# Expert gates spread by a DMA broadcast, with two ScalarE results left in PSUM and one subtraction moved to GpSimd

## The diff under test

The gates of a sequence, transposed to one row for each expert, are stored to DRAM and come back by two broadcast DMAs for each two steps, 64 partitions each. The matmul that spread them and its copy by ScalarE are gone, and so is the split of the gates into three bf16 parts. ScalarE's tanh of the logits is written in place in PSUM and read there by VectorE; the first half of the gated output gets its bias and factor 0.5 on ScalarE in place in PSUM, and VectorE forms (tanh + 1) * it in one operation. The gates that are left are subtracted on GpSimd. The logits, the gates and their transposition move from steps 12 and 13 to steps 6 to 8. "..." inside a line of the diff stands for entries that stay.

```diff
-    C_STORE = 4
+    C_STORE, G_STORE = 4, 5
...
-    AT = {..., "logits": 36, ..., "gT": 41}
+    AT = {..., "logits": 18, ..., "gT": 26}
-    AT_DVE = {..., "gates": 40, ...}
+    AT_DVE = {..., "gates": 20, ...}
-    AT_POOL = {"norm": 1, "rest": 35, "sum": 36, "residual": 36}
+    AT_POOL = {"norm": 1, "chosen": 23, "rest": 35, "sum": 36, "residual": 36}
...
-    ORDER = [j for i in range(N) for j in MISC[3 * i] + [f"S{i}"] + MISC[3 * i + 1] + [f"G{i}"] + MISC[3 * i + 2]]
+    ORDER = [j for i in range(N) for j in MISC[3 * i] + [f"S{i}"] + MISC[3 * i + 1] + MISC[3 * i + 2]]
...
-        gT = sb("gT", [STACK, 2, L], bf16)
+        gT = sb("gT", [E, L])
-        Gs = sb("Gs", [P, 4, L])
+        Gs = sb("Gs", [P, 2, 2, L])
...
+        g_dram = nc.dram_tensor("g_rows", (2, E, L), fp32, kind="Internal").ap()
...
@@ SyncE @@
+            def store_g(stage, now, s):
+                wait_emptied(sp, stage, now, "gT")
+                sp.dma_start(g_dram[s.par], gT[:]).then_inc(g_stored, 16)
+            def load_g(s, k):
+                for a in range(P // F):
+                    rows_2 = g_dram[s.par, 4 * k:4 * k + 4].rearrange("(n a) l -> a n l", a=P // F)[a]
+                    sp.dma_start(Gs[a * F:(a + 1) * F, k % 2],
+                                 rows_2.unsqueeze(0).broadcast_to([F, 2, L])).then_inc(g_in[k % 2], 16)
...
             load_c(first_seq, 0)
+            store_g("pro", None, first_seq)
+            sp.wait_ge(g_stored, 16)
+            load_g(first_seq, 0)
...
                     if k == C_STORE and stage != "last":
                         store_c(after(s))
+                    if k == G_STORE and stage != "last":
+                        store_g(stage, s, after(s))
...
                         load_c(after(s), 0)
+                        sp.wait_ge(g_stored, 16 * s.b + 32)
+                    if stage != "first" or k >= 1:
+                        sp.wait_ge(hg_ready, s.b * N + 2 * k)
+                    if k < N // 2 - 1:
+                        load_g(s, k + 1)
+                    else:
+                        load_g(after(s), 0)
...
@@ GpSimd @@
             def gate(stage, now, i, n, ago=0, reused=True):
-                wait_emptied(pool, stage, now, f"G{i}", ago)
+                wait_emptied(pool, stage, now, f"S{i}", ago)
+                if i % 2 == 0:
+                    b = now.b - (1 if ago else 0)
+                    pool.wait_ge(g_in[i // 2 % 2], 32 * (b * (N // 4) + i // 4 + 1))
                 if reused:
                     pool.wait_ge(moe_done, n - 2)
-                nc.gpsimd.tensor_tensor(hg[:, i % 2], relu_s[:, i % 4], Gs[:, i % 4], ALU.mult).then_inc(hg_ready, 1)
+                nc.gpsimd.tensor_tensor(hg[:, i % 2], relu_s[:, i % 4], Gs[:, i // 2 % 2, i % 2],
+                                        ALU.mult).then_inc(hg_ready, 1)
+            def chosen(s):
+                pool.wait_ge(left_ready, s.b + 1)
+                if s is not first_seq:
+                    pool.wait_ge(g_stored, 16 * s.b)
+                nc.gpsimd.tensor_tensor(gtop[:], gates[:, :, 0:E], gates_left[:, :, 0:E],
+                                        ALU.subtract).then_inc(gtop_ready, 1)
...
@@ ScalarE @@
-                nc.scalar.activation(lth[:], ps[:, RING + k, 0:T * E].rearrange("p (j e) -> p j e", j=T), ACT.Tanh,
-                                     scale=0.5).then_inc(emptied[k], 1)
+                nc.scalar.activation(ps[:, RING + k, 0:T * E], ps[:, RING + k, 0:T * E], ACT.Tanh,
+                                     scale=0.5).then_inc(lth_ready, 1)
...
-                to_sbuf(gT[:, s.par], ps[0:STACK, RING + k, 0:L // 2].bitcast(bf16)).then_inc(emptied[k], 1)
+                if s is not first_seq:
+                    act.wait_ge(g_stored, 16 * s.b)
+                to_sbuf(gT[:], ps[0:E, RING + k]).then_inc(emptied[k], 1)
...
+                k = wait_filled(act, stage, now, "g0")
+                nc.scalar.activation(ps[:, RING + k], ps[:, RING + k], ACT.Identity, bias=glb_half[:, 0:1],
+                                     scale=0.5).then_inc(g0_ready, 1)
...
-                    k = wait_filled(act, stage, s, f"G{i}")
-                    to_sbuf(Gs[:, i % 4], ps[:, RING + k]).then_inc(emptied[k], 1)
...
@@ VectorE @@
-                nc.vector.tensor_scalar(gates[:, :, 0:E], lth[:], 0.5, 0.5, ALU.mult, ALU.add)
+                nc.vector.tensor_scalar(gates[:, :, 0:E], ps[:, RING + k, 0:T * E].rearrange("p (j e) -> p j e", j=T),
+                                        0.5, 0.5, ALU.mult, ALU.add).then_inc(emptied[k], 1)
...
-                nc.vector.drain()
-                nc.vector.tensor_tensor(gtop[:], gates[:, :, 0:E], gates_left[:, :, 0:E], ALU.subtract)
-                nc.vector.drain()
-                nc.vector.tensor_copy(g3[:, :, 2 * E:], gtop[:])
-                nc.vector.drain()
-                nc.vector.tensor_tensor(grest[:], gtop[:], g3[:, :, 2 * E:], ALU.subtract)
-                nc.vector.drain()
-                nc.vector.tensor_copy(g3[:, :, E:2 * E], grest[:])
-                nc.vector.drain()
-                nc.vector.tensor_tensor(g3[:, :, 0:E], grest[:], g3[:, :, E:2 * E], ALU.subtract).then_inc(g3_ready, 1)
...
-                wait_emptied(dve, stage, now, "g1")
-                nc.vector.tensor_scalar(th2[:], th2[:], 0.5, 0.5, ALU.mult, ALU.add)
-                nc.vector.drain()
-                k = wait_filled(dve, stage, now, "g0")
-                nc.vector.scalar_tensor_tensor(m2, ps[:, RING + k], glb[:, 0:1], th2[:], ALU.add,
+                dve.wait_ge(g0_ready, s.b + 1)
+                k, _ = ring(stage, now, "g0")
+                nc.vector.scalar_tensor_tensor(m2, th2[:], 1.0, ps[:, RING + k], ALU.add,
                                                ALU.mult).then_inc(emptied[k], 1)
...
@@ VectorE, the first sequence @@
             front_bc("pro", None, first_seq)
+            front_gates("pro", None, first_seq)
             front_round(first_seq)
-            front_gates("pro", None)
...
@@ TensorE @@
-                    last = nc.tensor.matmul(ps[0:STACK, RING + k, j * P // 2:(j + 1) * P // 2].bitcast(bf16), g3[:, j],
-                                            ident16[:], is_transpose=True, start=True, stop=True)
+                    last = turn(ps[0:E, RING + k, j * P:(j + 1) * P], gtop[:, j])
...
-                    k = take(stage, s, f"G{i}")
...
-                    nc.tensor.matmul(ps[:, RING + k], pick_g[:, 2 * i:2 * i + 2].rearrange("p e f -> p (e f)"),
-                                     gT[:, s.par], start=True, stop=True).then_inc(filled[k], 1)
```

More of the change, by code:

```diff
@@ L54, in mamba_moe @@
     assert PAIRS == N and STACK == 3 * E and T * P == L and L == 512
-    AT = {"yT": 5, "m": 22, "glu": 33, "fin": 34, "xT": 7, "logits": 36, "conv0": 11, "conv1": 11, "conv2": 12,
-          "conv3": 12, "xdbl": 25, "dt": 29, "z0": 41, "z1": 43, "gT": 41}
+    AT = {"yT": 5, "m": 22, "glu": 33, "fin": 34, "xT": 7, "logits": 18, "conv0": 11, "conv1": 11, "conv2": 12,
+          "conv3": 12, "xdbl": 25, "dt": 29, "z0": 41, "z1": 43, "gT": 26}
     AT_ACT = {"moe": 5, "xn": 6, "exp": 32, "ln": 34}
-    AT_DVE = {"yz": 4, "glu": 35, "fin": 37, "stats": 1, "xT": 9, "gates": 40, "xc": 16, "bc": 28,
+    AT_DVE = {"yz": 4, "glu": 35, "fin": 37, "stats": 1, "xT": 9, "gates": 20, "xc": 16, "bc": 28,
               "round": 35, "z0": 42, "z1": 44, "dt": 41}
-    AT_POOL = {"norm": 1, "rest": 35, "sum": 36, "residual": 36}
+    AT_POOL = {"norm": 1, "chosen": 23, "rest": 35, "sum": 36, "residual": 36}
     JOBS = {"yT": ["yT0", "yT1"], "m": ["m"], "glu": ["g1", "g0"], "fin": ["fin0", "fin1"], "xT": ["xnT", "xn2T"],
@@ L121, in mamba_moe @@
         ident = sb("ident", [P, P])
-        ident16 = sb("ident16", [P, P], bf16)
         win_tap = hC[:, 3].rearrange("p h (k d) -> p (h k) d", d=D)
@@ L136, in mamba_moe @@
         cb_half = sb("cb_half", [P, H])
-        glb_half = sb("glb_half", [P, 1])
-        pick = sb("pick", [P, BC])
+        glb_half = sb("glb_half", [P, 2])
         pick_2 = sb("pick_2", [P, BC])
         pick_b = sb("pick_b", [STACK, N, P], f32r)
-        pick_g = sb("pick_g", [STACK, E, F], bf16)
         xt = sb("xt", [P, 2, T, D])
@@ L161, in mamba_moe @@
         sz = sb("sz", [P, 2, T, H * P])
-        lth = sb("lth", [P, T, E])
         gates = sb("gates", [P, T, E + TOP])
@@ L166, in mamba_moe @@
         gtop = sb("gtop", [P, T, E])
-        grest = sb("grest", [P, T, E])
-        g3 = sb("g3", [P, T, STACK], bf16)
-        gT = sb("gT", [STACK, 2, L], bf16)
+        gT = sb("gT", [E, L])
         bc2 = sb("bc2", [STACK, 2, L], f32r)
@@ L204, in mamba_moe @@
         c_stored, c_in = sem("c_stored"), [sem("c_in0"), sem("c_in1")]
+        g_stored, g_in = sem("g_stored"), [sem("g_in0"), sem("g_in1")]
         filled = [sem("filled0"), sem("filled1")]
@@ L216, in mamba_moe @@
         mv_ready, rstd_ready, xn_ready, xres_ready = sem("mv_ready"), sem("rstd_ready"), sem("xn_ready"), sem("xres_ready")
```

(70 more changed lines are left out.)

## What the kernel has to compute

```python
xn = layernorm(x)
# Mamba block (xn is normalised once more inside, with ln_g, ln_b)
xp, z = split(xn2 @ in_proj_w.T)                  # 256 channels each
xc = silu(conv4(xp) + conv_b)                     # causal, 4 taps
dt, Bm, Cm = split(xc @ x_proj_w.T)               # 8, 16, 16
dt = softplus(dt @ dt_proj_w.T + dt_proj_b)
h[t] = exp(dt[t] * A) * h[t-1] + dt[t] * xc[t] * Bm[t]    # 256 channels x 16 states
y = (sum over states of h * Cm + xc * D) * silu(z)
g = gelu(y @ out_proj_w.T) @ glu_w.T + glu_b
mamba = g[:, :128] * sigmoid(g[:, 128:]) + xn
# experts: 32 of size 64, the 4 largest gates of each token are kept
gates = sigmoid(xn @ expert_sel.T)
gate_full = gates where among the top 4, else 0
moe = sum over experts e of (relu(xn @ keys[e]) * gate_full[:, e]) @ values[e]
out = x + mamba + moe
```

## The kernel as it stood

| | |
|---|---|
| median of three runs | 1384.74 us (1384.36 to 1386.38) |
| the profiled execution, its own time | 1380.94 us |
| its span | 1379.1 us, about 84 us a sequence |
| granted TensorE clock, mean | 0.926 |
| VectorE busy | 1213.3 us (88%) |
| TensorE matmuls busy | 1203.8 us (87%) |
| GpSimd busy | 1071.6 us (78%) |
| ScalarE busy | 992.3 us (72%) |
| scan, mean of one (line 829) | 2283 ns, 256 times |
| product before the scan (lines 820, 823) | 1227 ns, 256 times |
| product with the C row on GpSimd (line 412) | 2379 ns, 256 times |
| the three operations on grest and g3 after line 657 (lines 659, 661, 663) | 6.5 + 3.6 + 4.7 = 14.8 us in all |
| DMA | 79.30 MB, 17.1% of the 16 engines' time |

### One profiled run, no edit

How to read it: one execution, slowest core, us unless ns; L and a number is a source line. 1 busy time by engine, 2 the same in 40 slices (tenths; PEclk the granted TensorE clock), 3 DMA queues, 4 the chain that set the end, 5 groups by cost and what they waited for, 6 DMA issues and landing times.

```text
span 1379.1 us, 19872 instructions
## 1 busy us (share of the span) xinstructions
PE 1203.8 (87%) x5971; PEld 835.5 (61%) x5971; DVE 1213.3 (88%) x1200; ACT 992.3 (72%) x1676; POOL 1071.6 (78%) x697
## 2 busy tenths in 40 slices
PE   6697988979888897998989989898888979889987
PEld 4465656556565665766556665566656656565654
DVE  5899898989989889888998989899898998888995
ACT  5675867868678685876868678685886858678673
POOL 1687878977788787878878789777887878687795
PEclk9698999999899998989989899998998989899899
DMA  4011111211111111112111112111111111121121
GB/s 121 23 71 43 49 68 55 71 54 52 56 61 54 54 62 61 46 54 69 62 46 54 61 54 69 53 56 52 61 54 53 62 61 46 54 68 62 42 73 31
DMA packets 40697, 79.30 MB, mean 57 GB/s; under 512 B 5114, under 2 KB 23490, under 8 KB 40642
## 3 DMA queue, kind: packets, MB, share of 16 engines
q1 hardware_dynamic: 40642, 78.75, 17.1%
HBM read 74.02 MB, written 4.72 MB: 57 GB/s over the span
## 4 chain that ended last, share of the span: by engine, by line
DVE 38%; PE 31%; issue 13%; ACT 12%; DVEq 5%; POOL 1%; ACTq 1%; POOLq 0%
DVE h L829 19%; PE ps L857 7%; PE ps L885 7%; PE ps L977 5%; PE ps L844 5%; DVE ps L820 5%; DVE ps L823 3%; DVE gtop L655 2%; PE ps L986 2%; PE ps L934 2%; ACT dA L554 2%; DVEq L645 1%; DVEq L696 1%; PE ps L1083 1%; ACT xn L434 1%
## 5 line engine op out<-in xcount | busy, mean ns | idle before, releaser
L412 POOL TENSOR_TENSOR hC<-h,Cs 128x1024 f32<-128x1024 f32 x256 | 609.0, 2379 | 181.9 <-DVE h L829 94.1
L829 DVE TENSOR_TENSOR_SCAN h<-dA,ps 128x1024 f32<-128x1024 f32 x256 | 584.5, 2283 | 22.8 <-DVE ps L820 0.5
L554 ACT ACTIVATE dA<-dt,a_neg 128x511 f32<-128x511 f32 x512 | 340.1, 715 | 37.5 <-DVE h L829 24.4
L371 POOL TENSOR_TENSOR hg<-relu_s,Gs 128x512 f32<-128x512 f32 x256 | 327.4, 1279 | 48.0 <-ACT Gs L422 48.0
L844 PE MATMUL ps<-ident,hC 128*128 128x128 f32 x2062 | 287.0, 285 | 10.1 <-DVE hC L734 7.1
L977 PE MATMUL ps<-hg,val_sb 128*128 128x512 f32 x512 | 284.6, 640 | 1.3 <-POOL hg L371 1.3
L844 PEld LDWEIGHTS ps<-ident,hC 128*128 128x128 f32 x2062 | 254.6, 147 | 40.3 <-issue 16.1
L857 PE MATMUL ps<-xnT,key_t 128*128 128x512 f32 x768 | 261.2, 451 | 10.9 <-DVE sz L674 9.7
L422 ACT ACTIVATE Gs<-ps 128x512 f32<-128x512 f32 x256 | 153.1, 598 | 123.2 <-PE ps L1083 121.3
L606 ACT ACTIVATE relu_s<-ps 128x512 f32<-128x512 f32 x256 | 152.0, 594 | 101.5 <-PE ps L857 100.1
L986 PE MATMUL ps<-bc,pick_b 96*128 96x512 f32 x256 | 146.0, 570 | 76.0 <-DVE h L829 75.9
(11 more groups left out here) (123 smaller groups left out, 1323.6 us busy)
## 6 DMA issues: line engine op xcount, KB each, us to landing
Cs<-c_rows SPq DMA_DIRECT2D x128, 512.0 KB, 3.5
xt<-in_L_attn_x_dram SPq DMA_DIRECT2D x16, 256.0 KB, 4.1
out_dram<-outb SPq DMA_DIRECT2D x16, 256.0 KB, 2.3
c_rows<-rows SPq DMA_DIRECT2D x16, 32.0 KB, 1.6
hC<-in_L_attn_in_proj_w_dram SPq DMA_DIRECT2D x1, 256.0 KB, 3.0
hC<-n_L_attn_out_proj_w_dram SPq DMA_DIRECT2D x1, 128.0 KB
hC<-in_L_attn_glu_w_dram SPq DMA_DIRECT2D x1, 128.0 KB
relu_s<-in_L_attn_x_proj_w_dram SPq DMA_DIRECT2D x1, 40.0 KB
```

Of the source, the lines that this page charges most:

```text
L371: nc.gpsimd.tensor_tensor(hg[:, i % 2], relu_s[:, i % 4], Gs[:, i % 4], ALU.mult).then_inc(hg_ready, 1)
L412: nc.gpsimd.tensor_tensor(hC[:, i % 4], h[:, i % 2], c_row, ALU.mult).then_inc(hc_ready, 1)
L554: last = nc.scalar.activation(dA[:, i % 2, hh, 1:L], dt[:, s.par, hh, 1:L], ACT.Exp, scale=a_neg[:, hh, i:i + 1])
L829: nc.vector.tensor_tensor_scan(h[:, i % 2].rearrange("p h t -> p (h t)"), dA[:, i % 2].rearrange("p h t -> p (h t)"), ps[:, low:low + 2].r ...
```

## Expected

No single engine was taken to hold a sequence; the chain ran mostly over VectorE and TensorE. Gains of 70 + 20 + 15 = 105 us, less 20 and 5, left 80: 1305 us, range 1272 to 1345.

## Measured

The edit saved 3.2% of the run time.

| | before | after |
|---|---|---|
| median of the timed runs | 1385.56 us (4 runs) | 1341.2 us (4 runs, 1336.09 to 1344.92) |
| ratio | | 0.9684, 95% interval 0.9656 to 0.9712 |
| span of the profiled execution | 1379.1 us | 1342.9 us |
| VectorE busy | 1213.3 us | 1182.3 us |
| TensorE matmuls busy | 1203.8 us | 1136.3 us |

What follows compares the result with a forecast made beforehand.

Steps and rivals of the forecast that it cites:

- VectorE's six operations: gtop subtraction, first cast, three small operations behind it, tanh scaling: 76 us removed from VectorE, 70 on the chain.
- The share of one of the six, 2% of the chain: The subtraction that makes gtop: alone 2% of the chain, so nearly all the removed VectorE work was taken as on it.
- GpSimd's 3.7 us a step and the moved logits: In plain steps, GpSimd's 2.38 + 1.28 us and the transferred logits set more steps: 20 us given back.
- the gains ahead of them: Sum before losses: 70 us from VectorE, 20 from TensorE, about 15 from waits for gates and copies; 105 us.
- TensorE's and ScalarE's part: Gate spreading: a fifth of 102 us of matmuls on the chain, 20 us; waits for gates and copies, about 15.
- the doubled broadcasts: Another 512 KB each two steps, asked for over 11 us ahead, 3.5 us landing for the same size: should be hidden.
- the way to a slower kernel that the prediction named: Broadcasts delay C rows and gates, GpSimd waits 0.5 us in 256 steps: 128 us lost, about 1408 us; slower: chance 0.06.
- the first sequence pays 5 us: In the first sequence, the store and load of the gates cost 5 us, given back from the gain.

## Review

### Why the prediction was right in direction and too large in size

The kernel went from 1385.6 to 1341.2 us. **The cause is the relief of VectorE**: with the gates still spread by matmul and copy and at their old places, it gave 38 us (1349.2 against 1386.8). The spread of the gates by DMA, with VectorE's work kept, gave 10 us (1377.0 against 1386.8). The move of the logits and gates gave nothing: with it undone the changed kernel took 1341.2 us too. These parts add up to the measured 44 us within their intervals. But each is worth something else beside the others. All eight combinations were timed (median us; the kernel before took 1384.4 to 1386.8 beside them). In the two relieved kernels with the matmul spread the gates are rounded once to bf16 instead of going as three parts, and the two with the DMA spread where VectorE keeps its work have ScalarE's results in PSUM as in the change.

| | matmul spread, old places | matmul spread, new places | DMA spread, old places | DMA spread, new places |
|---|---|---|---|---|
| VectorE keeps its work | 1385.6 | 1433.1 | 1377.0 | 1407.5 |
| VectorE relieved | 1349.2 | 1363.5 | 1341.2 | 1341.2 |

*That VectorE's six operations take 76 us, of which 70 lie on the path.* In the kernel that this was read from, with the gates at their old places, it was 38 (36 with the DMA spread). The share of one of the six, 2% of the chain, was carried over to all. It is 66 to 70 at the new places, but there the move has first cost 30 to 48. Two things were missed. First, most of the 76 us was not VectorE's own work. The subtraction to gtop took 1830 ns, the last subtraction of the split, of the same shape, 292; the first cast took 1047 ns and the second, of the same size, 227; the scaling of the tanh 970 ns in the mean and 0.40 us where GpSimd didn't hold it. The short ones, from the kernel before, and the scaling when VectorE's work was put back into the changed kernel:

```profile
L663 DVE TENSOR_TENSOR g<-grest,g 128x128 bf16<-128x128 f32 x16 | 4.7, 292 | 1.2
L661 DVE CAST g<-grest 128x128 bf16<-128x128 f32 x16 | 3.6, 227 | 1.2
```

```profile
L752 DVE TENSOR_SCALAR th<-th 128x512 f32<-128x512 f32 x16 | 6.4, 403 | 8.1 <-ACT th L547 8.1
```

At these short times the six operations are 16 x (0.29 + 0.23 + 0.29 + 0.23 + 0.29 + 0.40) = 28 us, and the other 48 us were waits for GpSimd's instruction in progress. Waits of this kind come and go with what else is changed. In the changed kernel dt, dtu (dt times xc), the rounding of exp and xc, four operations that read SBUF alone, are 58 us longer without a change to them, and VectorE's busy time is only 31 us less. 22 of the 58 are dt's and come with the move (2820 ns, and 1442 with the move undone), and xc is longer by the DMA spread (2371 ns with the spread alone). Second, when VectorE is freed another engine holds the path. With the relief alone VectorE was busy 64.5 us less (1148.8 against 1213.3), but the kernel gained 38: VectorE stood idle 34 us more, and TensorE's share of the chain went from 31% to 55%, VectorE's from 38% to 16%.

The Trainium skill, in SBUF — State Buffer, section "SBUF: two separate sides", says that VectorE and GpSimd share one pair of ports as an exclusive lock, held for a whole instruction, and that it concerns VectorE's operations in a two-port mode or, against a GpSimd operation that reads SBUF, with two inputs in SBUF. The traces agree as far as they go: dt, dtu and xc, with two inputs in SBUF, waited, while the scan and the products with an input in PSUM kept their 2283 to 2285 and 1226 to 1228 ns in every run. The rounding and the casts, with one input, waited too; whether they ran in a two-port mode, the trace doesn't tell.

*That 20 us are given back because GpSimd's 3.7 us a step and the moved logits set more steps.* The direction was right, and no run gives this term a size of its own. The moved places cost 48 us when made alone, 30 with the DMA spread, 14 with the relief and nothing with both. That GpSimd's work is waited for shows in the kernel in which GpSimd was held back while dt and dtu ran: they fell from 2820 and 2072 ns to 1250 and 1281, VectorE was 36 us less busy in all, and the kernel took 1361.7 us instead of 1341.2. Freeing one of two engines that take turns at the cost of the other gained nothing here. That the time still fell inside the range, 4 us from its end, owes something to these 20 us: the gains ahead of them were put at 105, and measured one by one they are 48.

*That TensorE's and ScalarE's part brings 20 + 15 us.* Measured 10 with VectorE's work kept, 8 with VectorE relieved at the old places (1349.2 to 1341.2) and 22 at the new ones (1363.5 to 1341.2). TensorE did lose 67 us of busy time and GpSimd its waits for the gates' copies, but while VectorE has its old work TensorE holds little of the path (20% of the chain with the DMA spread alone, VectorE 50%). Another 10 us of this part were lost to something that the prediction didn't see, the late load of x.

*That the doubled broadcasts are hidden.* For the gates and the C rows, yes: they landed in 4.1 and 3.9 us (3.5 before for the C rows), and no idle time of GpSimd is put down to either; so the way to a slower kernel that the prediction named, 0.5 us of waiting in each step, didn't occur. But the new waits stand on the same in-order queue of SyncE ahead of the load of x. VectorE waited 11.2 us for x instead of 2.4, and with the load of x put in front the kernel took 1331.3 us, 10 us less.

*That the first sequence pays 5 us for the store and load of the gates.* The size was right by luck: GpSimd's first product with a C row starts at 56.8 us instead of 50.7, but with the load of x put in front it starts at 51.7. So about 5 of the 6 us are the late x, and 1 is left for the rest.

A higher clock doesn't explain the gain. The granted TensorE clock was 0.926 before and 0.939 after, but 0.950 in the kernel with the move alone, which was the slowest, at 1433.1 us.

What stays open is why the move, which costs 48 us when it is made alone (1433.1 against 1384.4), costs nothing in the full change. Alone, dt, dtu and the tanh's scaling stand 52 us longer behind GpSimd, and the subtraction to gtop and the rounding 28 us shorter; VectorE is busy 14.5 us more in all and idle 38 us more, half of that ahead of the scans. What makes both vanish with the relief and the DMA spread no run shows.

### What to carry to other kernels

A duration in the profile may hold the wait for another engine: compare an instruction's mean with the shortest time of its shape before counting it as work that can be removed. Where VectorE and GpSimd take turns at SBUF, the gain of a removed VectorE operation is neither its recorded time nor its short time: here 76 us recorded, 28 us short, brought 38 us at one place and 66 at another. Less work on VectorE helped, and an input in PSUM kept an operation out of the turns; moving the wait from one engine to the other didn't help. When a DMA is added to a queue that is issued in order, look at what stands behind its wait: here a load that nobody had touched came late, and cost 10 us.

### What the runs showed of the hardware that wasn't expected

- GpSimd is delayed by VectorE as well as the other way round: its product of 128x512, 1.28 us alone, took 2.26 us when it started during dt.
- One input in SBUF can be enough for it: the rounding, fp32 from SBUF to SBUF, took 0.69 us alone and up to 2.50 us beside GpSimd's product. Not every such operation waits: MAX8, with one input in SBUF, took at most 0.20 us, though GpSimd worked beside all 64 of them in the kernel before.
- A row store of 64 KB landed in 1.6 us with the gates at the old place and in 5.0 us at the new one, where it is issued under 1 us behind a broadcast of gates; the kernel took 1341.2 us with either place.
